# Three PSUM banks in turn for attention scores, and one shared by stack transposes, maxima and counts

**Profile.** How to read it: one execution, slowest core, us unless ns; L and a number is a source line. 1 busy time by engine, 2 the same in 40 slices (tenths; PEclk the granted TensorE clock), 3 DMA queues, 4 the chain that set the end, 5 groups by cost and what they waited for, 6 DMA issues and landing times.

```text
span 1171.9 us, 22701 instructions
## 1 busy us (share of the span) xinstructions
PE 929.8 (79%) x6326; PEld 631.1 (54%) x6327; DVE 738.0 (63%) x1950; ACT 512.4 (44%) x1102; POOL 321.3 (27%) x515
## 2 busy tenths in 40 slices
PE   2699955787888888878878887654999999999960
PEld 1488853565555565555555554322666666666640
DVE  4777734677877778887768876643444444544425
ACT  1677712445554545554545554421333333333320
POOL 0000001123332244342243432121333433334330
PEclk9999986899999999999989999866999999999995
DMA  5222100000010000010000100323333333333429
GB/s 127 73 80 82 55 1 1 1 10 23 24 28 15 22 28 25 21 28 16 21 27 19 28 25 18 113 82 84 56 60 55 56 63 55 58 61 55 63 37 281
DMA packets 68728, 57.90 MB, mean 49 GB/s; under 512 B 26472, under 2 KB 60426, under 8 KB 68699
## 3 DMA queue, kind: packets, MB, share of 16 engines
q1 hardware_dynamic: 45619, 35.07, 11.0%
q0 software_dynamic: 18272, 17.83, 9.2%
q10 hardware_dynamic: 4808, 4.65, 1.2%
HBM read 29.76 MB, written 27.18 MB: 49 GB/s over the span
## 4 chain that ended last, share of the span: by engine, by line
PE 51%; DVE 20%; issue 8%; POOL 7%; ACT 5%; DMA 5%; SPq 1%; DVEq 1%; ACTq 0%; POOLq 0%
PE bank L850 15%; PE bank L865 8%; POOL x_rows L1763 5%; PE bank L544 3%; DVE pool L1430 3%; PE bank L583 3%; PE bank L651 3%; PE bank L756 3%; PE bank L857 2%; PE bank L685 2%; POOL pool L1687 2%; PE bank L603 2%; PE bank L681 1%; DVE pool L1220 1%; DMA h_rows<-pool 1%
## 5 line engine op out<-in xcount | busy, mean ns | idle before, releaser
L850 PE MATMUL bank<-WH,pool 128*128 x560 | 191.0, 382 | 1.1 <-DVE pool L1636 1.1
L1649 DVE TENSOR_TENSOR pool<-bank,pool 128x256 f16<-128x256 f32 x140 | 52.9, 419 | 167.3 <-ACT pool L1099 153.0
L1430 DVE TENSOR_REDUCE pool<-bank 125x4 f32<-125x500 f32 x192 | 123.8, 673 | 33.4 <-PE bank L685 32.9
L1682 POOL TENSOR_TENSOR gate_p<-mhalf 1x1 f32<-1x1 f32 x134 | 32.4, 242 | 385.7 <-DVE pool L1546 185.3
L1012 ACT ACTIVATE pool<-bank 125x500 f32<-125x500 f32 x192 | 104.1, 584 | 44.3 <-PE bank L709 44.1
L1802 POOL DMA_INDIRECT h_rows<-pool x70 | 108.8, 1555 | 24.6 <-issue 24.6
L865 PE MATMUL bank<-pool 128*128 x840 | 105.4, 274 | 2.3 <-DVE pool L1649 1.4
L850 PE MATMUL bank<-WL,pool 128*128 x280 | 107.1, 383 | 0.0
L544 PE MATMUL bank<-pool 128*125 128x256 f16 x768 | 92.2, 278 | 8.8 <-DVE pool L1220 8.8
L865 PEld LDWEIGHTS bank<-pool 128*128 128x128 f16 x840 | 75.6, 97 | 37.0 <-issue 27.0
L544 PEld LDWEIGHTS bank<-pool 128*125 128x125 f16 x768 | 86.7, 139 | 15.3 <-issue 9.0
(11 more groups left out here) (245 smaller groups left out, 1944.8 us busy)
## 6 DMA issues: line engine op xcount, KB each, us to landing
pool<-x_rows SPq DMA_DIRECT2D x70, 128.0 KB, 2.2
pool<-in_L_ffn_Wg SPq DMA_DIRECT2D x16, 256.0 KB, 2.6
pool<-in_L_ffn_Wu SPq DMA_DIRECT2D x16, 256.0 KB, 2.9
pool<-in_L_ffn_Wd SPq DMA_DIRECT2D x8, 512.0 KB, 3.4
h_rows<-pool SPq DMA_DIRECT2D x16, 250.0 KB
pool<-h_rows SPq DMA_DIRECT2D x8, 448.0 KB
out<-pool ACTq DMA_DIRECT2D x8, 448.0 KB
pool<-x_rows SPq DMA_DIRECT2D x70, 6.0 KB, 1.6
```

Source lines behind the costliest of these rows:

```text
L850: last = mm(bank((G, U)[which], (F,)), xp[:, c], flat(wp[:, ds(e, 1), c, F * which:F * (which + 1)]), start=(c == 0 and n == 0), stop=(c = ...
L1430: V.tensor_reduce(heads, bank(RING[n % 2], (2, 2, T), parts=T), AX.X, ALU.max).then_inc(s["b_s_max"], 1)
```

**Timings so far.**

| | before |
|---|---|
| median of 3 runs | 1171.44 us |
| the profiled execution's own time | 1173.72 us |
| its span | 1171.9 us |
| TensorE matmul busy (PE) | 929.8 us, 79% |
| VectorE busy (DVE) | 738.0 us, 63% |
| ScalarE busy (ACT) | 512.4 us, 44% |
| GpSimd busy (POOL) | 321.3 us, 27% |
| maxima of the score units (DVE L1430), x192 | 123.8 us, 673 ns each; idle before them 33.4 us |
| exponentials (ACT L1012), x192 | 104.1 us, 584 ns each; idle before them 44.3 us |
| copies of the stacks (ACT L1003), x48 | 46.4 us, 1002 ns each; idle before them 44.7 us |

**Computes.**

```python
h = tok(x)                                  # silu(xm @ W_h + b_h) @ W_o + b_o + xm @ W_r + b_r, width 256
h = h + attn(layernorm(h))                  # one head of 256, q, k, v, scores and probabilities quantized to 10 bits
h = h + ffn(layernorm(h))
# ffn: rmsnorm, q (16 heads of 16), k and v (4 heads of 16), rope
scores = einsum('bqhd,bkhd->bhqk', q, k) / sqrt(16)      # causal mask, softmax
h = clip(residual + softmax(scores) @ v @ Wo, -100, 100)
# rmsnorm, router over 8 experts, top 2 of 8
out = clip(h + sum over the two experts of w_e * (silu(x @ Wg_e) * (x @ Wu_e)) @ Wd_e, -100, 100)
```

**Modification.** The two banks 0 and 7 that took stack transposes, maxima and counts become one, bank 0, and bank 7 joins the ring. A score unit now waits for the reader of the unit three before it. Stack 1 waits for ScalarE's copy of stack 0. Score unit 2 moves ahead of the transposes of stack 2, in one group with units 0 and 1.

```diff
@@ -293,7 +293,7 @@
 
 
 
-        YB, CB, VB, RING = (1, 2), (0, 7), (3, 4), (5, 6)
+        YB, CB, VB, RING = (1, 2), 0, (3, 4), (5, 6, 7)
 
 
         names = """ld_const ld_x ld_tok ld_bias ld_attn ld_ffn ld_vec ld_wgu0 ld_wgu1 w_high w_split d_high d_split ld_wd0 ld_wd1 stacked
@@ -658,9 +658,9 @@
 
                 if f == 0:
                     pe.wait_ge(s["b_stacks"], z + 1)
-                if f >= 2:
-                    pe.wait_ge(s["b_T"], z * STACKS + (f - 1))
-                o = bank(CB[f % 2], (4, QT, 128), f16)
+                if f >= 1:
+                    pe.wait_ge(s["b_T"], z * STACKS + f)
+                o = bank(CB, (4, QT, 128), f16)
                 for h in range(4):
                     for t in range(QT):
                         src = kst[0:T, t, WINDOW[h]:WINDOW[h] + 2 * SLOT] if f == 0 else qst[0:T, PAIRS * t + 4 * (f - 1) + h]
@@ -674,9 +674,9 @@
                     two, (t, k) = n // 3, BLOCKS[n % 3]
                     if n % 6 == 0:
                         pe.wait_ge(s["b_T"], z * STACKS + (2 + n // 6))
-                    if n >= 2:
-                        pe.wait_ge(s["b_s_max"], z * UNITS + (n - 1))
-                    o = bank(RING[n % 2], (2, 2 * T), parts=T)
+                    if n >= 3:
+                        pe.wait_ge(s["b_s_max"], z * UNITS + (n - 2))
+                    o = bank(RING[n % 3], (2, 2 * T), parts=T)
                     if t == k:
                         mm(flat(o), identb[0:T, 0:T], maskqb[0:T, :].unsqueeze(1).to_broadcast([T, REP, T]),
                            start=True, stop=False, skip_group_check=True)
@@ -690,7 +690,7 @@
             def z_transpose_max(z):
                 pe.wait_ge(s["b_mx2"], z + 1)
                 for t in range(QT):
-                    last = tr(bank(CB[1], (QT, 128), f16)[0:2 * NH, t, 0:T], mx2[0:T, t], identh[0:T, 0:T])
+                    last = tr(bank(CB, (QT, 128), f16)[0:2 * NH, t, 0:T], mx2[0:T, t], identh[0:T, 0:T])
                 last.then_inc(s["b_mxT_ps"], 1)
 
             @optional
@@ -699,9 +699,9 @@
                 g, (t, k) = n % NKV, BLOCKS[n // NKV]
                 if n == 0:
                     pe.wait_ge(s["b_D"], z * 32 + 32)
-                if n >= 2:
-                    pe.wait_ge(s["b_exp"], z * UNITS + (n - 1))
-                o = bank(RING[n % 2], (REP * T,), parts=T)
+                if n >= 3:
+                    pe.wait_ge(s["b_exp"], z * UNITS + (n - 2))
+                o = bank(RING[n % 3], (REP * T,), parts=T)
                 if t == k:
                     mm(o, identb[0:T, 0:T], maskkb[0:T, :].unsqueeze(1).to_broadcast([T, REP, T]),
                        start=True, stop=False)
@@ -779,7 +779,7 @@
             def c_count(c):
 
                 pe.wait_ge(s["b_both"], c + 1)
-                o = bank(CB[0], (3, NE), parts=T)
+                o = bank(CB, (3, NE), parts=T)
                 mm(o[:, 0], beforeb[0:T, :], both[0:T, 0], start=True, stop=True)
                 mm(o[:, 1], onesb[0:T, :], both[0:T, 0], start=True, stop=False)
                 mm(o[:, 1], beforeb[0:T, :], both[0:T, 1], start=False, stop=True)
@@ -787,11 +787,10 @@
                 mm(o[:, 2], onesb[0:T, :], both[0:T, 1], start=False, stop=True).then_inc(s["b_cnt_ps"], 1)
 
             def step(z, c, b, a, n=None):
-                z_scores(z, 0, 1)
+                z_scores(z, 0, 1, 2)
                 z_transpose_stacks(z, 2)
                 c_context_back(c)
                 b_transpose(b)
-                z_scores(z, 2)
                 c_transpose_context(c)
                 z_scores(z, 3, 4)
                 b_project(b)
@@ -1000,7 +999,7 @@
             def z_copy_stack(z, f):
                 act.wait_ge(s["b_T_ps"], z * STACKS + (f + 1))
                 dst = KTs if f == 0 else QTs[:, 4 * (f - 1):4 * f]
-                A(dst.rearrange("p h (t n) -> p (h t) n", t=QT), bank(CB[f % 2], (4 * QT, 128), f16)[:, :, 0:T],
+                A(dst.rearrange("p h (t n) -> p (h t) n", t=QT), bank(CB, (4 * QT, 128), f16)[:, :, 0:T],
                   ACT.Copy).then_inc(s["b_T"], 1)
 
             @optional
@@ -1009,7 +1008,7 @@
                     if n == 2 * NKV:
                         act.wait_ge(s["b_pv_ps"], z * NB + 1)
                     act.wait_ge(s["b_st_ps"], z * UNITS + (n + 1))
-                    A(PT[n // NKV % 2][0:T, n % NKV], bank(RING[n % 2], (REP * T,), parts=T), ACT.Exp,
+                    A(PT[n // NKV % 2][0:T, n % NKV], bank(RING[n % 3], (REP * T,), parts=T), ACT.Exp,
                       scale=float(HD) ** -0.5).then_inc(s["b_exp"], 1)
 
             @optional
@@ -1427,7 +1426,7 @@
                         two = n // 3
                         dve.wait_ge(s["b_s_ps"], self.i * UNITS + (n + 1))
                         heads = mxu[0:T, n % 3].rearrange("p (a b) -> p b a", a=2)[:, 2 * two:2 * two + 2]
-                        V.tensor_reduce(heads, bank(RING[n % 2], (2, 2, T), parts=T), AX.X, ALU.max).then_inc(s["b_s_max"], 1)
+                        V.tensor_reduce(heads, bank(RING[n % 3], (2, 2, T), parts=T), AX.X, ALU.max).then_inc(s["b_s_max"], 1)
 
                 @optional_stage
                 def negate_split_max(self):
@@ -1445,7 +1444,7 @@
 
                     dve.wait_ge(s["b_mxT_ps"], self.i + 1)
                     V.tensor_copy(mxT[0:2 * NH].rearrange("p (t n) -> p t n", t=QT),
-                                  bank(CB[1], (QT, 128), f16)[0:2 * NH, :, 0:T]).then_inc(s["b_mxT"], 1)
+                                  bank(CB, (QT, 128), f16)[0:2 * NH, :, 0:T]).then_inc(s["b_mxT"], 1)
 
                 @optional_stage
                 def copy_context(self):
@@ -1536,7 +1535,7 @@
                 def place(self):
 
                     c, ch = self.i, self.ch
-                    cn = bank(CB[0], (3, NE), parts=T)
+                    cn = bank(CB, (3, NE), parts=T)
                     dve.wait_ge(s["b_cnt_ps"], c + 1)
                     ch.link(V.tensor_tensor(posn[0:T], cn[:, 0:2], over_t(run[0:T]), ALU.add))
                     V.tensor_tensor(run[0:T], run[0:T], cn[:, 2], ALU.add)
```

**Outcome.** New time over old: 1.0208, so slower.

The changed kernel takes 1195.82 us (median of 4 runs, 1189.07 to 1198.87) against 1170.8 us for the kernel before, now the median of 4 runs (1168.86 to 1171.7): 25.0 us more, a ratio of 1.0208 with a 95% interval of 1.0162 to 1.0255. The forecast was 1172.8 us. The profiled execution took 1196.92 us, its span is 1195.1 us.

What follows compares the result with a forecast made beforehand. The prediction took each 35.0 us step as bound by a chain of waits through VectorE, GpSimd's scatters and TensorE. Terms +2.1, +0.7 and -1.4 us summed to +1.4 us, 1172.8 us, range 1168.0 to 1178.0.

Steps and rivals of the forecast that it cites:

- The ring gives nothing in the steady state: Mid-kernel steps: score maxima and exponentials seldom wait for a bank on the chain, so a third bank gives nothing there.
- The delay of the scores: Each step's start: scores 0.7 us later, context about 1.15 us later, nearly all slack; 0.15 us left, +2.1 us over 14 steps.
- +0.7 us for the first boundary: First step boundary, with no scatter ahead: the later scores may cost the full +0.7 us.
- -1.4 us in the last attention step: Last attention step: the third bank saves an estimated 0.12 us for each of 12 exponentials, -1.4 us.
- the sum: Whole kernel: the steps, first boundary and last attention step together add +1.4 us, giving 1172.8 us.
- The early unit 2: Step's start: score unit 2, put ahead of stack 2, adds 0.43 us before the context's transposes, nearly all within slack.

**Why the prediction was wrong.**

The prediction was that the time would hardly move: 1172.8 us, in a range up to 1178.0. The kernel became 25.0 us slower, 1195.82 us against 1170.8.

**Main cause.** Two stack transposes that used two PSUM banks now share one, so the second waits for ScalarE's copy of the first. TensorE's one idle stretch of 1.55 us at the boundary of each pipeline step became two of 1.1 us, with 0.6 us of transposes between them. Behind that thinned stretch TensorE's granted clock fell from 2.4 to 1.2 GHz: the clock of the step was below full speed in 9 of 12 full steps instead of 2, each time with a fall at this boundary. Eight of these steps took 36.5 to 38.4 us instead of 35.3; the ninth, long before the change too (39.7 us), took 39.4. Two runs show it from both sides. With the second transpose back in a bank of its own, everything else as changed, the kernel took 1172.14 us, a ratio of 0.9997 to the kernel before. With the wait left in and six useless matmuls per image put into the gaps, it took 1177.85 us, with 9 of 12 full steps at 35.2 to 35.3 us. So of the loss of 25.0 us about 5.5 us remain with the useless matmuls (1177.85 minus 1172.4, the kernel before as measured beside it), and the other 19.5 us or so hang on the clock. In the profiles 19.8 us of the loss lie in the 15 attention steps and 4.3 us in the start of the pipeline ahead of them (79.0 against 74.7 us); the kernel without the wait took 76.0 us for that start, so 1.3 us of these 4.3 don't come from the wait.

**The ring gives nothing in the steady state: right.** It was said that the score units' maxima and exponentials seldom wait for a bank on the chain. With three banks the first four exponentials of a step do run back to back, where before they ran in pairs 0.25 us apart, but in a step at full clock stack 0 is transposed 14.57 us after the maxima (430.65 minus 416.08), exactly as before (520.53 minus 505.96), and the kernel with ring of three and without the wait ran at 0.9997 (0.9977 to 1.0017).

**The delay of the scores fits mostly into slack: right at full clock, each size a little short.** Foreseen were scores 0.7 us later, the context 1.15 us later, and 0.15 us per step left on the chain, +2.1 us over 14 steps. Counted from the first transpose of stack 0, in a step at full clock the scores start 0.82 us later (3.42 against 2.60 us) and the context 1.25 us later (5.00 against 3.75). VectorE waits 0.16 us for the context and takes it 1.48 us after its norm starts (436.34 minus 434.86), against 1.24 us before (525.98 minus 524.74): 0.24 us, which is +3.4 us over 14 steps, and such a step takes 35.2 to 35.3 us instead of 35.0. It takes both parts, the wait and score unit 2 moved ahead of the third stack's transposes; with the wait alone, or with unit 2 back in its old place, a full-clock step takes 35.0 to 35.1 us.

**+0.7 us for the first boundary: about right at full clock.** In the kernel with the useless matmuls, whose clock was up there, VectorE takes the first context 3.03 us after its norm starts (245.70 minus 242.67), against 2.16 us before (243.73 minus 241.57): 0.87 us.

**-1.4 us in the last attention step: too large.** The last image's first four exponentials start over 2.50 us (779.62 to 782.12) against 2.61 us before (755.40 to 758.01), which is 0.1 us and not 0.12 us for each of twelve. ScalarE turns to the copy that follows the twelfth 16.67 us after the first one starts, against 16.52 us before, so nothing was saved there. Between the later pairs it idles mostly for transfers of weights, not for a bank.

**The step that failed: the sum had no term for the clock.** Every duration in it was read at full clock, and the delay was priced as work moved inside slack; what the new gaps would do to TensorE's clock was put at nothing, without a reason. The runs show about 19.5 us there. The slack was real for the chain and not for TensorE's clock: behind a delay of which VectorE noticed 0.24 us at full clock, the clock fell in 9 of 12 steps. The rows read ahead of the prediction could not price it, and nothing in the trace of before showed how near the regular steps were to a fall: the clock fell there only in the two full steps, of 37.2 and 39.7 us, in which TensorE had stood idle for 2.15 and 3.67 us waiting for VectorE's norm. The Trainium skill ("TensorE: Matmul & The Clock Gate", section "A second HAM failure mode: psum-queue depth-cycling") tells of a kernel in which TensorE idled briefly between groups of matmuls while it cycled through PSUM banks, and the clock swung between its two levels. The trace of the changed kernel agrees: neither idle stretch of TensorE at this boundary was over 1.10 us, and the clock fell and rose again; here the waits were for the copy out of one shared bank.

**The early unit 2.** Score unit 2 now runs ahead of the third stack's transposes. It was counted as +0.43 us ahead of the context, inside slack. At full clock that held but for the 0.24 us. At the low clock it did not: with unit 2, the third stack's transposes and the context all at 1.2 GHz, VectorE waited 1.79 us in place of 0.16. With unit 2 in its old place the kernel took 1184.81 us (1.0100), with it early 1.0208.

**What to carry to other kernels.**

When a wait is put on TensorE, ask twice: does the chain notice, and what does TensorE do meanwhile. A gap that costs the chain next to nothing can be followed by a fall of the clock that costs more than the gap (here a step with one fall is 0.9 to 1.6 us longer, for 0.64 us more of idle time, two stretches of 1.10 and 1.09 us against one of 1.55). Compare the granted clock step by step. To tell clock from dependency, fill the gap with matmuls that nobody reads: if the time comes back although the waits stay, it was the clock.

Before two uses are put into one bank, look for the moment when the second must wait for the reader of the first and TensorE has nothing else to do. Here the third bank of the score ring is idle at that moment and could serve the second transpose too, and that took the loss away.

**What was not expected of the hardware.**

- In the kernels before and with the second transpose in its own bank, TensorE's clock stayed up in ten of twelve full steps, with one idle stretch of 1.55 us at the boundary. With two of 1.1 us, 2.19 us in all, it fell in six to nine of twelve. Whether the longer sum or the split matters no run separates.
- The falls don't come in every step, though the instructions are the same: steps of 35.3, 36.9 and 37.8 us stand in one execution, and the runs spread wider with them (1189.07 to 1198.87 us, against 1168.86 to 1171.7).
- Two steps of the changed kernel, of 38.4 and 38.3 us, had a further fall, which began about 9 us after the transposed maxima, ahead of the one at the boundary. The timeline of one of them, TensorE alone, at the counts and the transposes of the probabilities:

```profile
348.58 0.62 PE L709 MATMUL bank<-pool 128*125 128x500 f16 x2
350.13 0.66 PE L622 MATMUL bank<-identh,pool 125*125 125x125 f16 x4 [0.93 <-DVE pool L1361]
350.58 0.62 PE L706 MATMUL bank<-maskkb,identb 125*125 125x500 bf16 x1
351.00 0.62 PE L709 MATMUL bank<-pool 128*125 128x500 f16 x1
```

TensorE stood idle for 0.93 us before the transposes, where the kernel before has 0.55 to 0.58 us: with three banks it is done with its score units sooner and waits longer for VectorE. The mask matmul then starts 0.42 us ahead of the next, so the clock was low. The changed kernel and the one with only the third score unit put back in its old place each showed two such falls. The kernel with the wait and two banks showed none. The one with three banks and no wait, and the one with the useless matmuls, stood idle for the same 0.93 us and showed none either, so the ring of three alone does not bring them. That it takes part in them is a reading of the traces; no run was made for it alone.
